# Dispatch softmax of a Soft-MoE layer with the logarithm of its sum in the exponent, and two evictions moved ahead of its exponential

### Which function is being tuned?

```python
logits = jnp.einsum('bmd,dnp->bmnp', x, phi)
dispatch = jax.nn.softmax(logits, axis=0)
bsz, m, n, p = logits.shape
combine = jax.nn.softmax(logits.reshape(bsz, m, n * p), axis=-1).reshape(bsz, m, n, p)
slots = jnp.einsum('bmd,bmnp->bnpd', x, dispatch)
y = jnp.einsum('bnpd,nde->bnpe', slots, W) + b[None, :, None, :]
out = jnp.einsum('bnpd,bmnp->bmd', y, combine)
```

### Which lines change?

The dispatch weight exp(logit - max) / sum is computed as exp(logit - (max + log(sum))). ACT takes one logarithm in each chunk (`f_log`), VectorE adds it to the maximum (`dispatch_shift`, a step after the sum), and POOL subtracts the result; VectorE's reciprocal and POOL's multiplication by it in each quad go. ACT does the evictions `y_hi(y, 0)` and `slots_hi(s, 0)` ahead of the wait for the shifted dispatch logits and of their exponential. TensorE's expert product waits at its start for the low part of the first half of the slots only, and for the second half ahead of the first product that reads it.

```diff
-        MAX_AT, DIFF_AT, FACTOR_AT, SCALE_AT, SUM_AT = (NQ + n for n in (2, 3, 4, 6, 7))
+        MAX_AT, DIFF_AT, FACTOR_AT, SCALE_AT, SUM_AT, SHIFT_AT = (NQ + n for n in (2, 3, 4, 6, 7, 8))
...
             def expert_pair(y, half):
 
-                pe.wait_ge(sig["f_slots_lo"], DT * (y + 1))
+                pe.wait_ge(sig["f_slots_lo"], DT * y + 1)
...
                     for k in range(DT):
+                        if x_ == 0 and k:
+                            pe.wait_ge(sig["f_slots_lo"], DT * (y + 1))
...
-                if d is not None:
-                    act.wait_ge(sig["f_d_shifted"], d + 1)
-                    nc.scalar.activation(flat(f_d), flat(f_d), EXP).then_inc(sig["f_d_exp"], 1)
                 if y is not None:
                     y_hi(y, 0)
                 if s is not None:
                     slots_hi(s, 0)
+                if d is not None:
+                    act.wait_ge(sig["f_d_shifted"], d + 1)
+                    nc.scalar.activation(flat(f_d), flat(f_d), EXP).then_inc(sig["f_d_exp"], 1)
...
-                    act.wait_ge(sig["f_dispatch"], d + 1)
+                    act.wait_ge(sig["f_d_exp"], d + 1)
...
+                n = chunk_at(t, SUM_AT)
+                if n is not None:
+                    act.wait_ge(sig["f_sum"], n + 1)
+                    if n:
+                        act.wait_ge(sig["f_shift"], n)
+                    nc.scalar.activation(f_log, f_sum, ACT.Ln).then_inc(sig["f_log"], 1)
...
                 nc.vector.reduce_sum(f_sum, f_factor.rearrange("p j n -> p n j"), AX.X).then_inc(sig["f_sum"], 1)
-                dve.wait_ge(sig["f_sum"], c + 1)
+
+            def dispatch_shift(c):
+
+                dve.wait_ge(sig["f_log"], c + 1)
                 if c >= 2:
-                    dve.wait_ge(sig["f_dispatch"], (c - 1) * NQ)
-                nc.vector.reciprocal(f_rsum[:, c % 2], f_sum).then_inc(sig["f_rsum"], 1)
+                    dve.wait_ge(sig["f_d_shifted"], (c - 1) * NQ)
+                nc.vector.tensor_tensor(f_shift[:, c % 2], f_max[:, c % 2], f_log, ALU.add).then_inc(sig["f_shift"], 1)
...
-                    pool.wait_ge(sig["f_max"], d // NQ + 1)
+                    pool.wait_ge(sig["f_shift"], d // NQ + 1)
...
-                    pool.tensor_tensor(f_d, logits[:, d % RINGQ], over_quad(f_max[:, d // NQ % 2]), ALU.subtract).then_inc(sig["f_d_shifted"], 1)
+                    pool.tensor_tensor(f_d, logits[:, d % RINGQ], over_quad(f_shift[:, d // NQ % 2]), ALU.subtract).then_inc(sig["f_d_shifted"], 1)
...
-                if d is not None:
-                    pool.wait_ge(sig["f_d_exp"], d + 1)
-                    pool.wait_ge(sig["f_rsum"], d // NQ + 1)
-                    pool.tensor_tensor(f_d, f_d, over_quad(f_rsum[:, d // NQ % 2]), ALU.mult).then_inc(sig["f_dispatch"], 1)
```

More of the change, by code:

```diff
@@ L233, in decoder_layer @@
             f_logits f_logits_read f_max4 f_chunkmax f_group_max f_max f_diff f_factor f_neg f_rowdiff f_rowmax f_keep
-            f_e_shifted f_e_exp f_e_added f_group_sum f_scaled f_sum f_rsum
-            f_d_shifted f_d_exp f_dispatch f_dispatch_hi f_dispatch_lo
+            f_e_shifted f_e_exp f_e_added f_group_sum f_scaled f_sum f_log f_shift
+            f_d_shifted f_d_exp f_dispatch_hi f_dispatch_lo
             f_slots f_slots_hi f_slots_lo f_y_psum f_y_hi f_y_lo f_combine f_cT_psum f_cT_hi f_cT_lo f_out f_acc
@@ L288, in decoder_layer @@
         f_factor = carve([GROUPS, P])
-        f_max, f_rsum = carve([2, P]), carve([2, P])
-        f_sum = carve([P])
+        f_max, f_shift = carve([2, P]), carve([2, P])
+        f_sum, f_log = carve([P]), carve([P])
         f_rowdiff = carve([B])
@@ L1263, in chunk_maxima @@
                 if c >= 2:
-                    dve.wait_ge(sig["f_d_shifted"], (c - 1) * NQ)
+                    dve.wait_ge(sig["f_shift"], c - 1)
                 nc.vector.reduce_max(f_max[:, c % 2], f_group_max.rearrange("p j n -> p n j"), AX.X).then_inc(sig["f_max"], 1)
@@ L1303, in chunk_sum @@
                 if c:
-                    dve.wait_ge(sig["f_rsum"], c)
+                    dve.wait_ge(sig["f_log"], c)
                 nc.vector.reduce_sum(f_sum, f_factor.rearrange("p j n -> p n j"), AX.X).then_inc(sig["f_sum"], 1)
-                dve.wait_ge(sig["f_sum"], c + 1)
+            def dispatch_shift(c):
+                dve.wait_ge(sig["f_log"], c + 1)
                 if c >= 2:
-                    dve.wait_ge(sig["f_dispatch"], (c - 1) * NQ)
-                nc.vector.reciprocal(f_rsum[:, c % 2], f_sum).then_inc(sig["f_rsum"], 1)
+                    dve.wait_ge(sig["f_d_shifted"], (c - 1) * NQ)
+                nc.vector.tensor_tensor(f_shift[:, c % 2], f_max[:, c % 2], f_log, ALU.add).then_inc(sig["f_shift"], 1)
             def between(t, l, e):
@@ L1387, in _ @@
                 l, e, s, y, turned, o = (quad_at(t, lag) for lag in (1, E_LAG + 1, S_LAG, Y_LAG, C_LAG + 1, O_LAG))
+                c = chunk_at(t, SHIFT_AT)
+                if c is not None:
+                    dispatch_shift(c)
                 if l is not None:
```

### Where does the old version spend its time?

One profiled execution on the slowest core, in us unless ns is written; L12 is line 12 of the kernel. 1 busy time (PEld: TensorE's weight loads), 2 busy tenths in 40 slices (PEclk: granted clock), 3 DMA queues, 4 the chain that ended last, 5 costly groups with the idle time before them and its releaser, 6 DMA issues.

```text
span 4314.2 us, 152273 instructions
## 1 busy us (share of the span) xinstructions
PE 3821.4 (89%) x50434; PEld 3098.8 (72%) x50434; DVE 3479.8 (81%) x10793; ACT 3451.7 (80%) x11325; POOL 2528.1 (59%) x2138
## 2 busy tenths in 40 slices
PE   4888888888888888887569999999999999999986
PEld 3566666666666666665368888888888888888865
DVE  4777777777777777777468888888888888888888
ACT  4988888888888898888457777777777777777765
POOL 1344444444444444445477777777777777777743
PEclk9999999999999999999689999999999999999998
DMA  1222222222222222222354444444444444444334
GB/s 54 71 69 75 66 72 70 68 75 66 75 69 66 75 66 78 66 67 72 93 157 143 141 143 143 149 138 146 139 148 140 146 145 142 145 139 146 113 106 142
DMA packets 544669, 456.00 MB, mean 106 GB/s; under 512 B 45696, under 2 KB 535936, under 8 KB 544256
## 3 DMA queue, kind: packets, MB, share of 16 engines
q1 hardware_dynamic: 544256, 450.28, 34.0%
HBM read 391.38 MB, written 33.55 MB: 98 GB/s over the span
## 4 chain that ended last, share of the span: by engine, by line
PE 42%; ACT 18%; issue 15%; DVE 13%; POOL 7%; ACTq 2%; DVEq 1%; SPq 1%; DMA 1%; POOLq 0%
PE bank_score_b L693 10%; ACT arena L795 7%; PE bank_turn L720 6%; PE bank_score_a L706 5%; ACT arena L804 4%; PE bank_value L594 3%; PE bank_score_s L745 3%; PE bank_score_b L690 2%; PE bank_turn L505 2%; PE bank_score_s L538 2%; PE bank_turn L514 2%; PE bank_score_a L555 2%; DVE arena L1328 2%; POOL arena L1494 2%; ACT arena L813 2%
## 5 line engine op out<-in xcount | busy, mean ns | idle before, releaser
L693 PE MATMUL bank_score_b<-arena 128*128 128x256 f16 x6144 | 819.6, 275 | 0.0
L795 ACT ACTIVATE arena<-arena 128x128 f32<-128x128 f32 x2048 | 798.7, 409 | 2.6 <-DVE arena L1059 2.4
L1445 POOL TENSOR_TENSOR arena<-arena 128x512 f32<-128x512 f32 x256 | 266.7, 1042 | 802.7 <-DVE arena L1093 802.6
L693 PEld LDWEIGHTS bank_score_b<-arena 128*128 128x128 f16 x6144 | 604.5, 98 | 69.9
L1035 DVE TENSOR_TENSOR arena<-bank_turn,arena 128x256 f16<-128x256 f32 (+3 forms) x704 | 331.5, 492 | 219.8 <-ACT arena L783 219.4
L783 ACT ACTIVATE arena<-bank_turn 128x256 f16<-128x256 f32 (+3 forms) x704 | 303.6, 444 | 217.8 <-PE bank_turn L505 121.9
L927 ACT ACTIVATE arena<-bank_score_b 128x512 f16<-128x512 f32 x512 | 303.3, 592 | 212.9 <-PE bank_score_b L693 212.7
L1328 DVE TENSOR_TENSOR arena<-bank_score_b,arena 128x512 f16<-128x512 f32 x512 | 351.2, 686 | 135.4 <-ACT arena L927 129.4
L706 PE MATMUL bank_score_a<-arena 128*128 128x128 f16 x6144 | 432.2, 221 | 5.0 <-POOL arena L1518 2.5
L720 PE MATMUL bank_turn<-arena 128*128 128x128 f16 x6144 | 395.7, 222 | 41.5 <-DVE arena L1237 29.0
L795 ACT ACTIVATION_READ_ACCUMULATOR arena<-arena (+1 forms) x2048 | 427.3, 209 | 0.0
(11 more groups left out here) (138 smaller groups left out, 11891.9 us busy)
## 6 DMA issues: line engine op xcount, KB each, us to landing
arena<-scratch_x2T SPq DMA_DIRECT2D x256, 512.0 KB, 4.7
arena<-scratch_x_parts SPq DMA_DIRECT2D x256, 512.0 KB, 3.9
arena<-in_mask_dram SPq DMA_DIRECT2D x256, 256.0 KB, 2.9
arena<-arena SPq DMA_DIRECT2D x1536, 16.0 KB, 1.8
arena<-in_x_dram SPq DMA_DIRECT2D x128, 128.0 KB, 2.8
arena<-in_w_ffn_dram SPq DMA_DIRECT2D x64, 256.0 KB, 4.2
arena<-in_ctx_dram SPq DMA_DIRECT2D x64, 128.0 KB, 2.6
scratch_x<-arena SPq DMA_DIRECT2D x64, 128.0 KB, 1.8
```

Source lines behind the costliest of these rows:

```text
L693: last = mm(dst, f_slT[:, y % 2, a, k, x_].rearrange("p b s -> p (b s)"), f_w[:, slot, p, k, x_, :], start=False, stop=k == DT - 1 and i == 2)
L795: last = nc.scalar.activation(c_prob[:, r, :], c_prob[:, r, :], ACT.Exp, bias=c_negmax[:, r:r + 1], scale=-1.0, accum_out=one(c_sum[:, st. ...
```

### What were the times without the change?

| | |
|---|---|
| time, median of 3 | 4309.92 us |
| the profiled execution: its time, its span | 4315.96 us, 4314.2 us |
| granted TensorE clock, mean, in full speeds | 0.951 |
| busy over the span: PE, DVE, ACT, POOL | 89%, 81%, 80%, 59% |
| FFN stage, 3000 to 3500 us: PE, DVE, ACT, POOL busy | 489.03, 439.46, 396.31, 386.03 us |
| FFN stage, 4000 to 4200 us: PE, DVE, ACT, POOL busy | 174.10, 164.52, 146.20, 125.63 us |

### Did it help?

Change in run time: -1.4%.

The kernel after takes 4250.7 us (median of 4, 4247.1 to 4256.21) against 4311.07 us of the kernel before (median of 4): a ratio of 0.9862, 95% interval 0.9845 to 0.9879, or 60 us less. The forecast was 4280 us, range 4262 to 4302.

The account below looks back on a forecast made before the run. The prediction took TensorE to set the pace of the FFN stage. Gains of 21 us (steady steps) and 11 us (last steps), less 2 us for hand-overs, made 30 us less: 4280 us, range 4262 to 4302.

Parts of the forecast that it names:

- The steady term: FFN steady steps, about 1730 us: evictions ahead of ACT's wait for POOL save 21 us, 60% of 36 us.
- The multiplication: POOL in the FFN stage: it loses 256 multiplications, which are off the path; no gain counted.
- The last steps: End of the FFN stage: the split wait starts four products earlier, 0.44 us in some 25 steps, 11 us.
- The rival: ACT: separate exponential and logarithm tables, 32 loads, 41 us on the path, 4321 us; one table held likelier, no separate chance.
- the hand-over of the logarithm: FFN chunks: logarithm and shift add one short hand-over in each of 16 chunks, charged with 2 us.

### Why the time fell twice as far as forecast

**The main cause.** TensorE paces the FFN stage (in the kernel before it was busy 489.03 of 500 us), and it stood idle in short pieces, because ACT's evictions of its results stood behind waits for POOL. The change takes away both of these waits: the evictions now stand ahead of the dispatch exponential, and ACT no longer waits in mid-step for a POOL multiplication. Neither part does it alone. The new order of ACT alone made the kernel 3.7% slower (4471.92 us), and the logarithm form alone made it 0.46% faster (4293.19 us). Both together, with TensorE's expert product still waiting for both halves of the slots, made it 0.83% faster (4275.64 us); with that wait split it is 4250.7 us. The wait of ACT's exponential for POOL came back 16 times in 500 us, 19.0 us in all, at four steps of each chunk of 16, and these steps took 8.5 to 9.1 us where 7.7 us is TensorE's own work. Smaller delays in three other steps of a chunk went too; their cause was not traced.

**The steady term, forecast 21 us, measured 42 us.** The forecast let only the new order shorten the steady steps: ACT stood 1.18 us for POOL with the eviction behind it, 10.3 us of TensorE's waits in 500 us gave 36 us in the steady steps, and 60% of that was taken. The stall was read rightly, and it went; that the order alone removes it was not right, as the next part says. Added in this sequence, a steady chunk of 16 steps fell from 127.4 us to 125.8 us by the logarithm form, to 124.8 us by the new order and to 124.4 us by the split wait: over fourteen chunks 22, 14 and 6 us, the first two with the cost of the table loads in them.

The size failed at two steps of the sum. The first was to take only 60% of TensorE's waits as curable, on the guess that VectorE's own queue made the rest. Of 11.0 us idle in 500 us, 2.0 us were left, and none with the table loads taken away as well: there every steady step is 7.7 us and the chunk 123.5 us. The second was to read the stall from the idle time alone. 11.0 us in 500 us is 2.2%, but 127.4 against 123.5 us is 3.1%. Each restart costs more than its wait: in the chain of waits of the kernel before, the first product behind a wait takes 0.27 us where one in a stream takes 0.11. An estimate from these: 36 restarts at 0.16 us add about 6 us to the 11, 3.4% in all, which more than covers the 3.1%. These lines are from that chain:

```profile
3202.34 0.70 DVE arena L1328
3203.05 0.14 issue
3203.18 0.27 PE bank_score_b L690
3203.45 0.66 PE bank_score_b L693 x6
3204.11 0.11 PE bank_score_b L690
```

The Trainium skill, TensorE: Matmul & The Clock Gate, section Single matmul latency, gives (398 + N)/2.4 ns for a single bf16 product of N columns at full clock, and its section Step-by-step: what each phase is for says that each product in a stream costs about N cycles. Estimates from these for 256 columns are 272 ns and, at 2.4 GHz, 107 ns. The trace agrees, with 0.27 and 0.11 us for fp16 products.

Fourteen chunks at 3.9 us (127.4 to 123.5) would have been 55 us; the table loads took 13 us of them back.

**The multiplication, forecast as off the path, was not neutral.** It was priced at nothing. In the old order the logarithm form gave 1.6 us in a chunk (127.4 to 125.8 us), although the table loads came with it. In the new order the multiplication stands between ACT's exponential and ACT's next instruction, in a loop with TensorE that closes in 8.57 us against 7.7 us of TensorE's work. Leaving the multiplication out of the kernel with the new order alone, with no logarithm, brought it from 4471.92 to 4257.54 us. The prediction credited the new order with the whole steady gain; without the multiplication's removal that order would have cost 160 us. POOL's busy share, 386 of 500 us, shows nothing of this.

**The last steps, forecast 11 us, measured 16 us.** The forecast was that TensorE's split wait for the slots lets four products of 0.11 us start earlier in some 25 steps. That it pays there was right: alone it gave 14 us in the last 32 steps, and taken out of the kernel after it cost 14 us there. It moves the release of the product one VectorE operation forward, from the low part of the slots to that of the expert outputs, and in the kernel after these start 0.60 us apart (4157.20 and 4157.80 us). The last 32 steps, kernel before and kernel after (start and end, length, then PE, PEld, DVE, ACT, POOL busy, granted clock, DMA share, GB/s):

```profile
4012.80:4289.80 277.00, 229.04 (x3368) 192.35 (x3364) 233.77 (x491) 192.78 (x465) 149.02 (x124) 0.93 0.38 118
3969.50:4230.30 260.80, 223.58 (x3367) 186.81 (x3364) 222.41 (x491) 196.92 (x470) 113.04 (x94) 0.95 0.41 126
```

TensorE's idle time fell by 10.7 us (from 48.0 to 37.2 us), and its busy time by 5.5 us for the same products, at a granted clock of 0.95 instead of 0.93. The split wait alone brought 8.6 us less idle and 5.1 us less busy time, with the clock again at 0.95. So the idle part was about as large as forecast, and the term came out too small because it held nothing for the clock. All three profiled kernels with the split wait have 0.95 in their last 32 steps, and all five without it have 0.92 or 0.93. That the shorter stalls raised the clock fits this, but no run separates the two. The sum also had nothing for the split wait in the steady steps, where it gave 0.7 us in a chunk alone and 0.4 us in the kernel after. In all the split wait was worth 20 to 25 us by the times, not 11.

**The rival, 32 table loads all on the path, 4321 us.** The loads came, against what was held likelier, and 27 us of their 41 us were absorbed. With the logarithm replaced by a copy the kernel took 4236.57 us, 14 us less: with the loads, one step in each chunk is 8.6 instead of 7.7 us. The load in front of the logarithm lengthens no step in the kernel after (the step that it falls in stays at 7.7 us). By ACT's timeline the one in front of the next exponential does, since the combine exponentials and the second pair of evictions stand behind it. So the sum lacked a cost of 14 us. The 2 us that it charged for the hand-over of the logarithm weren't there: with the copy in its place every hand-over stays, and no steady step is longer than 7.7 us. By the Trainium skill, ScalarE: Activation LUTs, section Table sets, logarithm and exponential can share a set and need one load; in this trace each logarithm is followed by a new load for the exponential. The same page's section What ACT_TABLE_LOAD costs has 1283 ns for a load, and the trace agrees, with 1283 ns.

**The sum with measured terms.** Steady 42 us, which holds the table loads, and last steps 16 us, together 58 of the 60 us. The forecast had 30 us, and the range ended 11 us above the measured time.

### What carries over to other kernels?

When an in-order engine both evicts a product and waits for a slower helper in the same step, look at what stands behind each of its waits, not at how busy the helper is; moving the eviction forward is safe only if no other round trip to the helper is left ahead of the next eviction. Follow the loop once with the new order before pricing it: here the same three moved lines cost 160 us with the round trip in place and gained 18 us with it removed (4293.19 to 4275.64 us). Count a stall of TensorE with its restart, in this trace idle time plus some 0.16 us for each. Settle whether a new function brings table loads before giving it a price.

### What did the runs show of the hardware?

- The compiled kernel changes the activation table twice for each logarithm between exponentials: 33 loads of 1283 ns where there was one. The instruction behind a load starts 0.01 to 0.02 us after its end (3204.18 + 1.28, then 3205.47), and the 32 added loads have 0.6 us of idle time in front of them in all, so a change costs about 1.3 us of ACT. The 2.66 us with a drain that the Trainium skill, ScalarE: Activation LUTs, section What ACT_TABLE_LOAD costs, gives for a switch isn't seen in this trace.
- Two kernels with the same work on TensorE differ by 3.1% of a chunk (127.4 us before, 123.5 us with the copy for the logarithm) where the profile shows TensorE 97.8% and 100% busy. The counts of matmuls in 500 us, 8041 and 8295, differ by 3.2% and so show the pace better than the busy times, 489.03 and 500.00 us, which differ by 2.2%. In the kernel after they are 8228 and 498.02 us.
- In the last 32 steps the same 3368 matmuls kept TensorE busy for 229.04 us at a mean granted clock of 0.93 and for 223.95 us at 0.95 (kernel before, and with the split wait alone).
